# Graph convolution with LayerNorm on one core: the LayerNorm's centring and scaling move from GpSimd to ScalarE, and start, root and tail are reordered

## The chip, the cores and the metric

The kernel runs on one core of one Trainium2 chip. The metric is the device time of one execution in microseconds (us). A core has TensorE (matmuls and transposes, into PSUM), VectorE, ScalarE, GpSimd, SyncE (here only a queue of transfers) and 16 DMA engines between HBM and SBUF. The engines run their own instruction lists in order and meet at semaphores.

## The reference

Eight graphs of 2048 nodes with 64 channels. `adj` is symmetric in pattern but not in values.

```python
Ws  = 0.5 * (W + swapaxes(W, -1, -2))          # W = adj, 8 x 2048 x 2048
A   = sigmoid(U @ U.T)                         # U: 2048 x 16, one A for all graphs
K   = Ws * A[None]
deg = maximum(K.sum(axis=-1), 1e-12)
d   = rsqrt(deg)
K   = K * d[:, :, None] * d[:, None, :]
z   = x + w_scale * einsum('bnm,bmc->bnc', K, x)
out = (z - mean(z)) / sqrt(var(z) + 1e-5)      # over the 64 channels
```

## The kernel before, in words

The node axis is cut into 16 tiles of 128 (`NT`), and these into 4 blocks of 4 tiles (`S`). K is symmetric, so of each graph ("batch" `b`) only the upper triangle of `adj` and of its transpose is loaded, packed by the host into 24 pieces (`PIECES`, lines 31 to 36): two for each of the first eight row tiles and one for each of the other eight, 1024 to 128 columns wide.

**SyncE's queue** (lines 196 to 215) loads for each piece the part of `adj` straight into its place in K and the part of the transpose into a ring `L` of `RING` words (lines 42 to 50); `RING_FREE[g]` is the number of pieces that must have been summed before the ring has room for piece g.

**VectorE** sets the order of the work (lines 405 to 424): per piece one sum K + L (`sum_piece`, line 296) and one product with A that also gives row sums (`times_a`, line 303), with small steps put between them by `extra` (line 393). Those are, per block, seven steps from the degree to the scaled x, `xs` (`scale_step`: row sums, `deg`, then after ScalarE's square root a reciprocal and one Newton step, then `xs`, line 340); the residual z = x + y dw of the batch before (line 348, 16 tiles behind piece 16) with the negated mean (line 358); and the variance of the batch before that (`deviation_step`, lines 363 and 309 to 318, from piece 7 on).

**TensorE** transposes tiles of K's upper triangle into PSUM `psM` (line 233, four tiles to a bank, four banks), so that the lower triangle ("mirrors") can be copied back, and forms y^T = sum over row tiles of xs^T K in `acc` (line 249): a "turn" is one row tile by one half of the columns, 32 turns a batch. `STAGES` (line 74) interleaves transposes of block I with turns of the block before it. y^T is drained by ScalarE in two halves into `yT` and transposed back into `psY` (line 259); the second half's transposes stand behind a turn of the next batch, which in turn waits for the copy of that half (line 241).

**ScalarE** (lines 483 to 528) forms A by sigmoid from 40 outer products of U that TensorE makes in four PSUM banks (line 432), then for each batch copies the mirrors out of PSUM with row sums (line 438; 15, 11, 7 and 3 of them in blocks 0 to 3), takes each block's root (line 450; block 2's behind all 7 mirrors), copies y (line 445: first half ahead of mirror 11 of block 0, second half behind mirror 14), and squares the centred z with row sums (line 455). It also issues the loads of U^T and x and the stores of the output.

**GpSimd** (lines 536 to 546) works on a whole batch at once: it subtracts the mean from z behind the residual, and multiplies with 1/std behind the variance's root, one 128x1024 instruction each.

After the loop (lines 417 to 424, 523 to 528) the last batch is normalised in two halves (`finish`), of which VectorE and ScalarE do the first entirely before the second.

## Time and profile before

| | us |
|---|---|
| median of 3 runs (lowest, highest) | 499.56 (498.45, 500.66) |
| the profiled execution's own time | 501.52 |
| its span, first to last instruction | 498.8 |
| busy: TensorE, VectorE, ScalarE, GpSimd | 416.4, 418.7, 225.8, 34.7 |
| mean granted TensorE clock | 0.93 |
| HBM read, written | 147.85 MB, 4.19 MB |

The trace is of one execution. An engine's busy time is the sum of its instructions; matmuls are pipelined, so that TensorE's is not time at its peak. In the views PE is TensorE, PEld its weight loads, DVE VectorE, ACT ScalarE, POOL GpSimd and SPq, ACTq the queues of transfers. L12 is line 12 of the kernel. Instructions of one engine may overlap by some tens of ns.

### The profile page before, as it was taken

What the parts mean: (1) busy time and instruction counts of PE and PEld (TensorE: products, weight loads), DVE (VectorE), ACT (ScalarE), POOL (GpSimd) and SP (SyncE); (2) the same over time, 40 slices, a digit from 0 to 9 for tenths busy, and PEclk for the clock granted to TensorE, in tenths of its full rate; (3) what the DMA queues carried; (4) which work ended last, traced back from release to release, by engine and by line L of the source; (5) the groups of instructions that cost most, each with busy time, mean ns of one, the idle gap of its engine ahead of it and who ended that gap; (6) DMA issues with size and microseconds to landing.
All of it is one profiled execution on the core that took longest, in us unless ns stands there. A gap on an engine that the chain in (4) does not pass through costs nothing.

```text
span 498.8 us, 7452 instructions
## 1 busy us (share of the span) xinstructions
PE 416.4 (83%) x2128; PEld 200.5 (40%) x2128; DVE 418.7 (84%) x1136; ACT 225.8 (45%) x931; POOL 34.7 (7%) x20
## 2 busy tenths in 40 slices
PE   2996978997899689987899688997899688997950
PEld 1664432543245333543245332543245332543320
DVE  0798879898999979997999979997899979993225
ACT  2677431553446343552446342652536343652532
POOL 0000000010010101010010101010010101010100
PEclk9999998998899899997899898997899998997995
DMA  7999989988899799897999799997999799860011
GB/s 279 405 388 390 340 296 389 386 309 314 302 380 320 292 373 387 309 338 276 341 383 310 299 368 380 332 346 263 353 382 316 291 370 398 312 226 1 0 43 43
DMA packets 58071, 152.54 MB, mean 306 GB/s; under 512 B 6576, under 2 KB 12720, under 8 KB 57904
## 3 DMA queue, kind: packets, MB, share of 16 engines
q1 hardware_dynamic: 55728, 143.16, 78.0%
q10 hardware_dynamic: 2304, 8.91, 4.5%
q8 instruction: 18, 0.29, 0.2%
q14 instruction: 21, 0.17, 0.1%
HBM read 147.85 MB, written 4.19 MB: 305 GB/s over the span
## 4 chain that ended last, share of the span: by engine, by line
DVE 46%; PE 31%; issue 9%; DMA 8%; ACT 5%; DVEq 0%
DVE K L296 18%; PE acc L249 17%; DVE K L303 16%; PE psM L233 8%; DMA L<-in_adj_t_dram 6%; DVE xz L348 5%; ACT low L438 4%; PE acc L224 3%; PE psY L224 2%; DMA low<-in_u_t_dram 2%; DVE xs L340 2%; ACT psY L468 1%; DVE nwt L312 1%; DVE inv L309 1%; PE psY L259 1%
## 5 line engine op out<-in xcount | busy, mean ns | idle before, releaser
L249 PE MATMUL acc<-K,xs 128*64 128x512 f32 x640 | 193.3, 619 | 3.5 <-issue 2.0
L303 DVE SCALAR_TENSOR_TENSOR K<-K,A 128x1024 f32<-128x1024 f32 (+4 forms) x192 | 195.7, 1022 | 0.0
L296 DVE TENSOR_TENSOR K<-K,L 128x1024 f32<-128x1024 f32 (+4 forms) x192 | 173.8, 908 | 15.8 <-DMA L<-in_adj_t_dram 15.4
L249 PE MATMUL acc<-low,xs 128*64 128x512 f32 x384 | 143.3, 697 | 43.9 <-DVE xs L340 43.9
L438 ACT ACTIVATE low<-psM 128x512 f32<-128x512 f32 x192 | 112.2, 596 | 96.6 <-PE psM L233 96.6
L233 PEld LDWEIGHTS psM<-ident,K 128*128 128x128 f32 x960 | 108.3, 145 | 76.2 <-issue 45.5
L233 PE MATMUL psM<-ident,K 128*128 128x128 f32 x960 | 129.4, 285 | 7.9 <-DVE K L303 6.4
L249 PEld LDWEIGHTS acc<-low,xs 128*64 128x64 f32 x384 | 35.9, 155 | 116.1 <-issue 63.4
L438 ACT ACTIVATE K<-psM 128x128 f32<-128x128 f32 (+2 forms) x96 | 36.1, 383 | 97.1 <-PE psM L233 96.4
L249 PEld LDWEIGHTS acc<-K,xs 128*64 128x64 f32 x640 | 49.7, 140 | 62.5 <-issue 59.1
L438 ACT ACTIVATION_READ_ACCUMULATOR low<-psM 128x1 f32 x192 | 39.1, 204 | 0.0
L348 DVE SCALAR_TENSOR_TENSOR xz<-psY,dw,xz 128x64 f32<-128x64 f32 x128 | 26.9, 280 | 9.5 <-PE psY L259 9.5
L545 POOL TENSOR_TENSOR xz<-xz,rstd 128x1024 f32<-128x1024 f32 x7 | 16.7, 2380 | 228.9 <-DVE rstd L318 228.9
L540 POOL TENSOR_TENSOR xz<-xz,nmean 128x1024 f32<-128x1024 f32 x7 | 17.3, 2476 | 209.8 <-DVE nmean L358 209.8
L224 PE MATMUL acc<-low 16*128 16x512 f32 (+2 forms) x40 | 23.6, 1071 | 9.5 <-DMA low<-in_u_t_dram 8.8
L309 DVE RECIPROCAL inv<-root 128x4 f32<-128x4 f32 x32 | 5.6, 175 | 27.1 <-ACT root L450 27.1
L455 ACT ACTIVATE psY<-xz 128x64 f32<-128x64 f32 x112 | 23.8, 212 | 0.0
L455 ACT ACTIVATION_READ_ACCUMULATOR psY<-xz 128x1 f32 x112 | 21.4, 191 | 0.0
L224 PE MATMUL psY<-low 16*128 16x512 f32 (+3 forms) x40 | 20.6, 944 | 0.0
L438 ACT ACTIVATION_READ_ACCUMULATOR K<-psM 128x1 f32 x96 | 19.1, 199 | 0.0
L432 ACT ACTIVATE A<-acc 128x512 f32<-128x512 f32 (+2 forms) x20 | 10.4, 564 | 13.3 <-PE psY L224 7.5
L224 PEld LDWEIGHTS acc<-low 16*128 16x128 f32 x40 | 9.1, 307 | 17.5 <-DMA low<-in_u_t_dram 8.8
(37 smaller groups left out, 145.3 us busy)
## 6 DMA issues: line engine op xcount, KB each, us to landing
K<-in_adj_dram SPq DMA_DIRECT2D x40, 448.0 KB, 6.2
L<-in_adj_t_dram SPq DMA_DIRECT2D x40, 448.0 KB, 5.6
K<-in_adj_dram SPq DMA_DIRECT2D x32, 512.0 KB, 5.9
L<-in_adj_t_dram SPq DMA_DIRECT2D x32, 512.0 KB, 4.6
K<-in_adj_dram SPq DMA_DIRECT2D x40, 384.0 KB, 5.1
L<-in_adj_t_dram SPq DMA_DIRECT2D x40, 384.0 KB, 5.6
K<-in_adj_dram SPq DMA_DIRECT2D x40, 320.0 KB, 5.7
L<-in_adj_t_dram SPq DMA_DIRECT2D x40, 320.0 KB, 5.9
```

Source lines behind the costliest of these rows:

```text
L224: nc.tensor.matmul(outer_bank[g][:, 0:n], UT[32 * g:32 * g + R, t * P:(t + 1) * P], UT[32 * g:32 * g + R, q0:q0 + n], start=True, stop=Tru ...
L233: last = nc.tensor.transpose(psM[:, g % S, r * P:(r + 1) * P], moving(I, J, r)[:, c * P:(c + 1) * P], ident[:, :])
L249: last = nc.tensor.matmul(acc[h * C:(h + 1) * C, m * SQ:(m + 1) * SQ], xs[:, I * S + r, :], moving(I, 2 * m + h, r), start=(I == 0 and r = ...
L296: nc.vector.tensor_tensor(row_piece(p), row_piece(p), ring_piece(b * NP + p), ALU.add).then_inc(sum_done, 1)
L303: nc.vector.scalar_tensor_tensor(row_piece(p), row_piece(p), 1.0, a_piece(p), ALU.mult, ALU.mult, accum_out=part[:, t, k:k + 1]).then_inc( ...
L309: nc.vector.reciprocal(r, root_in).then_inc(step, 1)
L348: return nc.vector.scalar_tensor_tensor(z, y_tile(t), dw[:, t:t + 1], z, ALU.mult, ALU.add, accum_out=zsum[:, t:t + 1])
L432: nc.scalar.activation(A[:, at:at + n], outer_bank[k % S][:, 0:n], ACT.Sigmoid).then_inc(a_ready, 1)
L438: nc.scalar.activation(to, psM[:, g % S, 0:n * P], ACT.Copy, accum_out=part[:, J * S + c, 2 + I:3 + I]).then_inc(k_low, 1)
L455: last = nc.scalar.activation(psY[:, t * C:(t + 1) * C], xz[:, b % 3, t, :], ACT.Square, accum_out=zsq[:, t:t + 1])
L540: nc.gpsimd.tensor_tensor(z, z, nmean[:, :].unsqueeze(2).to_broadcast([P, NT, C]), ALU.add).then_inc(centred, 1)
L545: nc.gpsimd.tensor_tensor(z, z, rstd[:, :].unsqueeze(2).to_broadcast([P, NT, C]), ALU.mult).then_inc(norm_done, 1)
```

## The change

- ScalarE's squares take z as it is and the negated mean as bias, so that z is never centred on its own.
- Behind the variance, VectorE makes `shift` = -mean/std as a sixth step, and ScalarE forms z rstd + shift in one Identity per tile, one tile behind each mirror from the 6th of block 0 (index 5) on, for 16 mirrors; the store follows the last. GpSimd's two instructions per batch are gone. VectorE normalises the last but one batch itself.
- Block 2's root stands behind its 5th mirror (index 4) and not behind its 7th.
- U^T is loaded first on SyncE's queue; x of batch 0 is loaded behind the 5th sigmoid, x of batch 1 at the end of batch 0. The outer products go through eight PSUM banks.
- The residuals of both halves of the last batch come ahead of the rest of its LayerNorm, and likewise both halves' squares; the first half of y is transposed behind the 6th of the last 8 turns.
- The ring has 3296 words; the LayerNorm's Newton step has scratch columns of its own.

```diff
-    RING = 3328
+    RING = 3296
+    NORMALISE_FROM = 5
@@ buffers
-        outer_bank = [acc[:, 0:SQ], acc[:, SQ:2 * SQ], psY[:, 0:SQ], psY[:, SQ:2 * SQ]]
+        outer_bank = [acc[:, 0:SQ], acc[:, SQ:2 * SQ], psY[:, 0:SQ], psY[:, SQ:2 * SQ]] + [psM[:, g, :] for g in range(S)]
+        NB = len(outer_bank)
@@ sync
-            sp.dma_start(wsc[:, :], w_scale.partition_broadcast(P)).then_inc(s_in, 16)
+            sp.dma_start(UT, u_t).then_inc(u_in, 16)
@@ tensor
-                if k >= S:
-                    pe.wait_ge(a_ready, k - S + 1)
+                if k >= NB:
+                    pe.wait_ge(a_ready, k - NB + 1)
...
-            stage(B, 0)
-            for m in range(2):
-                transpose_y(B - 1, m)
+            for n, (r, m) in enumerate(TURNS[S - 1]):
+                product(B - 1, S - 1, r, m)
+                if n == S + 1:
+                    transpose_y(B - 1, 0)
+            transpose_y(B - 1, 1)
@@ vector
+            def normalise_tile(b, t):
+                z = xz[:, b % 3, t, :]
+                return nc.vector.tensor_scalar(z, z, nmean[:, t:t + 1], rstd[:, t:t + 1], ALU.add, ALU.mult)
...
+                    else:
+                        dve.wait_ge(rstd_ready, b + 1)
+                        nc.vector.tensor_tensor(shift[:, :], nmean[:, :], rstd[:, :], ALU.mult).then_inc(shift_ready, 1)
...
-                if b >= 2 and 0 <= k < 5:
+                if b >= 2 and 0 <= k < 6:
                     deviation_step(b - 2, k)
...
+            dve.wait_ge(rstd_ready, B - 1)
+            for t in range(NT):
+                last = normalise_tile(B - 2, t)
+            last.then_inc(norm_done, 1)
+            for h in range(2):
+                last_residual(h)
             for h in range(2):
                 finish(h)
@@ scalar
             def squares(b, part_of):
-                act.wait_ge(centred, b + 1)
+                act.wait_ge(nmean_ready, b + 1)
...
+                                                bias=nmean[:, t:t + 1], accum_out=zsq[:, t:t + 1])
...
+            def normalise(b, n):
+                at = 1 * (n - NORMALISE_FROM)
+                if at not in range(NT):
+                    return
+                act.wait_ge(shift_ready, b + 1)
+                for t in range(at, min(at + 1, NT)):
+                    last = nc.scalar.activation(xz[:, b % 3, t, :], xz[:, b % 3, t, :], ACT.Identity,
+                                                bias=shift[:, t:t + 1], scale=rstd[:, t:t + 1])
+                if t == NT - 1:
+                    last.then_inc(norm_done, 1)
+                    store(b)
...
-            act.dma_start(UT, u_t).then_inc(u_in, 16)
-            load_x(0)
-            load_x(1)
+            act.dma_start(wsc[:, :], w_scale.partition_broadcast(P)).then_inc(s_in, 16)
             for k in range(NO):
                 sigmoid(k)
+                if k == S:
+                    load_x(0)
...
                     mirror(b, 0, J, c)
+                    if b >= 2:
+                        normalise(b - 2, CHUNK_BASE[0] + n)
                     if n == 7:
                         root_of_deg(b, 0)
...
                 for n, (J, c) in enumerate(CHUNKS[2]):
                     mirror(b, 2, J, c)
-                root_of_deg(b, 2)
+                    if n == 4:
+                        root_of_deg(b, 2)
+                    if b >= 2:
+                        normalise(b - 2, CHUNK_BASE[2] + n)
...
             for h in range(2):
-                finish(h)
+                last_squares(h)
+            for h in range(2):
+                last_root(h)
@@ gpsimd
-            for b in range(B - 1):
-                z = xz[:, b % 3, :, :]
-                pool.wait_ge(z_ready, b + 1)
-                pool.wait_ge(nmean_ready, b + 1)
-                nc.gpsimd.tensor_tensor(z, z, nmean[:, :].unsqueeze(2).to_broadcast([P, NT, C]),
-                                        ALU.add).then_inc(centred, 1)
-                pool.wait_ge(centred, b + 1)
-                pool.wait_ge(zsq_ready, b + 1)
-                pool.wait_ge(rstd_ready, b + 1)
-                nc.gpsimd.tensor_tensor(z, z, rstd[:, :].unsqueeze(2).to_broadcast([P, NT, C]),
-                                        ALU.mult).then_inc(norm_done, 1)
```

## Rows read from the trace of the kernel before

**Rows 1.** The page's busy table: busy us (share of the span) xinstructions.

```profile
PE 416.4 (83%) x2128; PEld 200.5 (40%) x2128; DVE 418.7 (84%) x1136; ACT 225.8 (45%) x931; POOL 34.7 (7%) x20
```

**Rows 2.** Windows: six batches, and the first loads; engines' busy us, then PEclk, DMA share, GB/s.

```profile
102.50:439.10 336.60, 294.01 (x1538) 137.51 (x1537) 312.54 (x834) 152.26 (x666) 29.61 (x12) 0.93 0.91 335
...
13.80:36.00 22.20, 22.20 (x69) 14.07 (x66) 20.07 (x29) 16.03 (x35) 0.00 (x0) 1.00 1.02 395
```

**Rows 3.** Timeline, last batches: start us, us, engine line op out<-in xcount [idle before <-releaser].

```profile
411.94 1.08 DVE L303 SCALAR_TENSOR_TENSOR K<-K,A 128x896 f32<-128x896 f32 x1
...
422.99 2.66 DVE L303 SCALAR_TENSOR_TENSOR K<-K,A 128x768 f32<-128x768 f32 x1
...
442.85 2.48 POOL L540 TENSOR_TENSOR xz<-xz,nmean 128x1024 f32<-128x1024 f32 x1 [18.02 <-DVE nmean L358]
...
443.49 2.79 DVE L303 SCALAR_TENSOR_TENSOR K<-K,A 128x896 f32<-128x896 f32 x1
```

**Rows 4.** Timeline, block 2's root in the last batch.

```profile
404.20 0.60 ACT L438 ACTIVATE low<-psM 128x512 f32<-128x512 f32 x1
...
405.34 0.22 ACT L450 ACTIVATE root<-deg 128x4 f32<-128x4 f32 x1
...
405.59 0.18 DVE L309 RECIPROCAL inv<-root 128x4 f32<-128x4 f32 x1 [1.99 <-ACT root L450]
```

**Rows 5.** Timeline, last batch, from the variance to the residual.

```profile
417.87 0.17 DVE L363 TENSOR_SCALAR var<-zsq 128x16 f32<-128x16 f32 x1
...
420.64 3.61 PE L249 MATMUL acc<-low,xs 128*64 128x512 f32 x8
...
425.65 1.94 PE L249 MATMUL acc<-low,xs 128*64 128x512 f32 x8
...
436.73 0.60 ACT L445 COPY yT<-acc 128x512 f32<-128x512 f32 x1
...
438.44 0.66 PE L259 MATMUL psY<-ident,yT 128*128 128x128 f32 x4
...
439.13 0.28 DVE L348 SCALAR_TENSOR_TENSOR xz<-psY,dw,xz 128x64 f32<-128x64 f32 x1 [0.29 <-PE psY L259]
```

**Rows 6.** Timeline, the same stretch of the batch before it.

```profile
362.67 0.17 DVE L363 TENSOR_SCALAR var<-zsq 128x16 f32<-128x16 f32 x1
...
381.56 0.66 PE L259 MATMUL psY<-ident,yT 128*128 128x128 f32 x4
...
383.00 0.28 DVE L348 SCALAR_TENSOR_TENSOR xz<-psY,dw,xz 128x64 f32<-128x64 f32 x1
```

**Rows 7.** Groups by line: busy us, mean ns of one, idle before it.

```profile
L455 ACT ACTIVATE psY<-xz 128x64 f32<-128x64 f32 x112 | 23.8, 212 | 0.0
...
L450 ACT ACT_TABLE_LOAD x1 | 1.3, 1283 | 0.0
```

**Rows 8.** Timeline, squares of the last batch's first half.

```profile
483.23 0.30 ACT L468 ACTIVATE psY<-xz,nmean 128x64 f32<-128x64 f32 x1
483.47 0.19 ACT L468 ACTIVATION_READ_ACCUMULATOR psY<-xz,nmean 128x1 f32 x1
```

**Rows 9.** Timeline, the start and VectorE's waits in the first two batches.

```profile
8.81 1.22 PE L224 MATMUL acc<-low 16*128 16x512 f32 x2 [8.81 <-DMA low<-in_u_t_dram]
...
13.83 1.23 DVE L296 TENSOR_TENSOR K<-K,L 128x1024 f32<-128x1024 f32 x1 [7.08 <-DMA L<-in_adj_t_dram]
...
42.81 0.18 DVE L309 RECIPROCAL inv<-root 128x4 f32<-128x4 f32 x1 [1.78 <-ACT root L450]
...
67.98 1.23 DVE L296 TENSOR_TENSOR K<-K,L 128x1024 f32<-128x1024 f32 x1 [1.66 <-DMA L<-in_adj_t_dram]
```

**Rows 10.** Timeline, the tail.

```profile
476.58 0.59 ACT L445 COPY yT<-acc 128x512 f32<-128x512 f32 x1 [5.45 <-PE acc L249]
...
480.59 0.28 DVE L348 SCALAR_TENSOR_TENSOR xz<-psY,dw,xz 128x64 f32<-128x64 f32 x1 [8.55 <-PE psY L259]
...
494.45 1.87 DVE L390 TENSOR_SCALAR xz<-xz,nmean,rstd 128x64 f32<-128x64 f32 x8
```

More of the change, by code:

```diff
@@ L116, in graph_conv_norm @@
         root = sb("root", [P, NT])
-        inv = sb("inv", [P, NT])
-        nwt = sb("nwt", [P, NT])
+        inv = sb("inv", [P, 2, NT])
+        nwt = sb("nwt", [P, 2, NT])
         d = sb("d", [P, NT])
@@ L127, in graph_conv_norm @@
         rstd = sb("rstd", [P, NT])
+        shift = sb("shift", [P, NT])
         acc = ctx.enter_context(nc.psum_tensor("acc", [P, 2 * SQ], fp32))
@@ L182, in graph_conv_norm @@
         nmean_ready = sem("nmean_ready")
-        centred = sem("centred")
         zsq_ready = sem("zsq_ready")
@@ L188, in graph_conv_norm @@
         rstd_ready = sem("rstd_ready")
+        shift_ready = sem("shift_ready")
         norm_done = sem("norm_done")
@@ L231, in turn_tiles @@
                     pe.wait_ge(k_low, g - S + 1)
+                else:
+                    pe.wait_ge(a_ready, NO)
                 for r in range(turned(I, J, c)[1]):
@@ L238, in product @@
                 pe.wait_ge(xs_ready, b * S + I + 1)
-                if I == 0 and r == 0:
-                    if b:
-                        pe.wait_ge(yT_ready, 2 * (b - 1) + m + 1)
-                    else:
-                        pe.wait_ge(a_ready, NO)
+                if b and I == 0 and r == 0:
+                    pe.wait_ge(yT_ready, 2 * (b - 1) + m + 1)
                 pe.wait_ge(k_low, chunk_at(b, I, I, S - 1) + 1)
@@ L304, in times_a, with rsqrt_step @@
                                                accum_out=part[:, t, k:k + 1]).then_inc(k_up, 1)
-            def rsqrt_step(k, square, root_in, to, cols, done, step, at):
-                r, n = inv[:, cols], nwt[:, cols]
+            def rsqrt_step(k, own, square, root_in, to, cols, done, step, at):
+                r, n = inv[:, own, cols], nwt[:, own, cols]
                 if k == 0:
@@ L332, in scale_step @@
                         dve.wait_ge(root_ready, S * b + I + 1)
-                    rsqrt_step(k - 2, deg[:, cols], root[:, cols], d[:, cols], cols, deg_step, deg_step, at + 1)
+                    rsqrt_step(k - 2, 0, deg[:, cols], root[:, cols], d[:, cols], cols, deg_step, deg_step, at + 1)
                 else:
@@ L367, in deviation_step, with last_residual @@
                         dve.wait_ge(std_ready, b + 1)
-                    rsqrt_step(k - 1, var[:, :], zsum[:, :], rstd[:, :], slice(0, NT), rstd_ready, ln_step, 3 * b)
-            def finish(h):
+                    if k < 5:
+                        rsqrt_step(k - 1, 1, var[:, :], zsum[:, :], rstd[:, :], slice(0, NT), rstd_ready, ln_step, 3 * b)
+                    else:
+                        dve.wait_ge(rstd_ready, b + 1)
+                        nc.vector.tensor_tensor(shift[:, :], nmean[:, :], rstd[:, :], ALU.mult).then_inc(shift_ready, 1)
+            def last_residual(h):
                 cols, n = halves[h], B - 1 + h
@@ L380, in finish @@
                                         ALU.mult).then_inc(nmean_ready, 1)
+            def finish(h):
+                cols, n = halves[h], B - 1 + h
                 dve.wait_ge(zsq_ready, n + 1)
@@ L385, in finish @@
                 for k in range(4):
-                    rsqrt_step(k, var[:, cols], zsum[:, cols], rstd[:, cols], cols, rstd_ready, ln_step, 3 * n)
+                    rsqrt_step(k, 1, var[:, cols], zsum[:, cols], rstd[:, cols], cols, rstd_ready, ln_step, 3 * n)
                 dve.wait_ge(rstd_ready, n + 1)
                 for t in range(NT // 2 * h, NT // 2 * (h + 1)):
-                    z = xz[:, (B - 1) % 3, t, :]
-                    last = nc.vector.tensor_scalar(z, z, nmean[:, t:t + 1], rstd[:, t:t + 1], ALU.add, ALU.mult)
+                    last = normalise_tile(B - 1, t)
                 last.then_inc(last_done, 1)
@@ L431, in sigmoid @@
                 at = a_at[t] + q0 - t * P
-                nc.scalar.activation(A[:, at:at + n], outer_bank[k % S][:, 0:n], ACT.Sigmoid).then_inc(a_ready, 1)
+                nc.scalar.activation(A[:, at:at + n], outer_bank[k % NB][:, 0:n], ACT.Sigmoid).then_inc(a_ready, 1)
             def mirror(b, I, J, c):
@@ L462, in root_of_var, with last_squares @@
                 nc.scalar.activation(zsum[:, :], var[:, :], ACT.Sqrt).then_inc(std_ready, 1)
-            def finish(h):
+            def last_squares(h):
                 cols, n = halves[h], B - 1 + h
@@ L470, in finish, with last_root @@
                 last.then_inc(zsq_ready, 1)
+            def last_root(h):
+                cols, n = halves[h], B - 1 + h
                 act.wait_ge(var_ready, n + 1)
@@ L503, in _ @@
                     mirror(b, 1, J, c)
-                    if n == 0 and b >= 2:
-                        store(b - 2)
+                    if b >= 2:
+                        normalise(b - 2, CHUNK_BASE[1] + n)
                     if n == 8:
@@ L510, in _ @@
                     mirror(b, 2, J, c)
-                root_of_deg(b, 2)
+                    if n == 4:
+                        root_of_deg(b, 2)
+                    if b >= 2:
+                        normalise(b - 2, CHUNK_BASE[2] + n)
                 for n, (J, c) in enumerate(CHUNKS[3]):
                     mirror(b, 3, J, c)
+                    if b >= 2:
+                        normalise(b - 2, CHUNK_BASE[3] + n)
                 if b:
@@ L520, in _ @@
                         squares(b - 1, k)
-                if 2 <= b + 1 < B:
+                if b + 1 < B:
                     load_x(b + 1)
```

3 lines of the change are left out of this document (1 added, 2 removed).

## The prediction

> **What bounds the kernel now.** I read the page's busy table first, then the windows, then the chain of waits, then the timelines of the last two full batches. The reader is to see in the table [rows 1] that VectorE is the busiest engine, 418.7 of 498.8 us. The six batches between the second and the last residual of the loop take 336.6 us, 56.1 us each, with VectorE busy 312.5 (93%), TensorE 294.0 (87%), ScalarE 152.3 (45%), GpSimd 29.6 (9%) and the DMA share at 0.91 [rows 2]. Three resources are thus within a few us of one another, and what one stops costing another may keep.
>
> The timeline shows why VectorE is so busy. A product with A of 128x896 takes 1.08 us undisturbed; when GpSimd's centring runs (2.48 us from 442.85) the same instruction takes 2.79, and a 128x768 one takes 2.66 beside the normalising [rows 3]. That is 1.71 us for the first; for the second at least 2.66 - 1.08 = 1.58, and as its twin is shorter still I take 1.71 too. There are 13 such (7 centrings, 6 normalisings in the loop). VectorE's other big idle is the reciprocal of block 2, which waits 1.99 us for ScalarE's root [rows 4]; such a wait stands in each of the six batches, and none is under 1.9.
>
> The batch falls into two stretches. From the variance (line 363) to the residual it was 439.13 - 417.87 = 21.3 us in the last batch [rows 5] and 383.00 - 362.67 = 20.3 in the one before [rows 6]; the mean of the six is 20.85. In it TensorE runs without a gap that VectorE causes, and its last y transposes start 18.9 us after the variance (381.56) or 20.6 (438.44). The residual may start 0.69 us after them (439.13 - 438.44). So this stretch is bound by TensorE or within 0.75 us of it (383.00 against 381.56 + 0.69). The difference of 1.7 us between the two batches is TensorE's clock: eight matmuls took 3.61 us at 420.64 where eight take 1.94 at full clock at 425.65 [rows 5]; it fell so in two of the six. From the residual to the next variance (35.3 us on the mean) VectorE sets the pace.
>
> **The change, part by part.**
>
> *GpSimd's centring goes.* Its stall is in the VectorE stretch: 1.71 us per batch, six times, and once more in the tail. Bounds: 0 (if a transfer or TensorE takes it) and 1.71; I take 1.71, since TensorE waits for xs there.
>
> *GpSimd's normalising goes.* Its stall is in the TensorE stretch. VectorE alone would do the stretch in 20.3 - 1.71 + 0.2 (the new shift product, by the spacing of its neighbours) = 18.8 us, but the y transposes are ready only at 19.6 or 21.3. What is late next is TensorE, so by itself this gives 20.3 to 19.6 in four batches and nothing in two.
>
> *ScalarE normalises a tile behind each of mirrors 5 to 20.* The price of one: a Square without bias takes 212 ns [rows 7]; with a bias from SBUF it takes 300, and its follower starts 0.24 us after it [rows 8]. The Identity has bias and scale, so one more of these 0.09: 0.33 us each. Bounds from the same rows: 0.15 (no cost for either operand) and 0.43 (nothing overlaps). Most are covered: ScalarE is idle for half of the batch. Not covered are those behind mirrors 11 to 14, which run back to back ahead of the copy of y's second half (436.73) [rows 5]; TensorE's next product waits for that copy, and the y transposes stand behind the product. Four times 0.33 = 1.3 us late (0.6 to 1.7). The two tiles behind mirrors 6 and 7 make block 0's root 0.66 late as well, but VectorE reaches the residual from there no later than TensorE. So the stretch becomes 18.9 + 1.3 + 0.7 = 20.9 or 22.6; with four and two batches as now 21.5 on the mean, 0.6 longer than before. The squares with a bias add 16 times 0.09 = 1.4 us to ScalarE in a stretch where it then idles for over 3 us: nothing.
>
> The Trainium skill ("ScalarE: Activation LUTs", What ACT_TABLE_LOAD costs) says that each [128,1] pointer operand adds about 93 ns to an ACTIVATE, which speaks against moving this work to ScalarE. The trace agrees for one operand (212 to 300 ns) [rows 7, 8] and has no instruction with two.
>
> *Block 2's root behind its 5th mirror, not its 7th.* The two mirrors that it no longer waits for take 405.34 - 404.20 = 1.14 us [rows 4]. VectorE waits 1.99 there, so all of it counts: 1.14 per batch (0 to 1.14). The wait behind a ring transfer just ahead of it (0.6) may go too, but the root absorbs that. In the tail TensorE is behind by itself and this gives nothing.
>
> *The ring of 3296 words.* Pieces are multiples of 128 words, so one slot of 128 is lost and not 32 words: 25 fit, not 26. Followed through lines 44 to 50, in a steady batch the loads for pieces 0, 1, 8, 16 and 21 may go out later than now, those for 2, 3 and 17 earlier. Now piece 2 has to wait until piece 0 of its own batch is summed. I take 0 and bound it by -0.6 and +1.66 us a batch (the largest wait for a transfer in the loop) [rows 9].
>
> Per batch: -1.71 - 1.14 + 0.6 = -2.25; six batches: -13.5 us.
>
> *The start.* U^T now arrives at 8.81 us, beside two loads of x; VectorE's first sum is at 13.83 [rows 9]. Loads run at 395 GB/s and share 1.02 from there to 36 us [rows 2], so what counts is bytes: one x (0.5 MB) less ahead is 1.3 us. U^T alone at the head of its queue lets TensorE begin some 3 us earlier, and eight banks take away its waits for ScalarE; block 0's transposes then wait for VectorE and not for A, and VectorE's wait of 1.78 us for the first root shrinks; as the transfers have little in hand there I take half, 0.9. In batch 1 the waits for transfers (1.66 and two small ones, 2.5 in all) lose 2.5 less the 1.3 of the x moved there: 1.2. Sum 3.4, bounds 0 and 8 (5 us of earlier first sum and all waits).
>
> *The tail.* 1.7 for the last centring. y's first half is drained at 476.58 and its residual starts at 480.59, behind four products of the other half (3.3 us); two of them are ahead of it now: 1.6, less 0.3 since ScalarE's copy now stands behind a store that waits for VectorE's 16 normalisings (16 x 0.23 = 3.7 us by the last of rows 10): 1.3. Then the two halves, now 15.7 us one after the other (480.59 to 496.3) [rows 10]: 2.0 for a residual and mean, two lots of squares of 2.65 (8 at a spacing of 0.33: 0.24 to the read of the sum [rows 8] and 0.09 from there), 0.4 for the roots, 3.0 for half 0's steps and tiles, 3.1 for half 1's = 13.8, 1.9 less. Sum 4.9; bounds 2 and 7.
>
> Together 3.4 + 13.5 + 4.9 = 21.8 us off the profiled execution, whose span of 498.8 lies in a time of 501.52. The median of the runs shown is 499.56, 0.4% lower; the same 21.8 off it gives 477.8 us.
>
> **Rivals.**
>
> 1. *VectorE keeps the whole gain.* TensorE idles 3 to 5 us a batch for xs; if less idling also holds its clock up, the TensorE stretch shortens with VectorE's. Then each batch gives 2 x 1.71 + 1.14 = 4.56, six 27.4 and not 13.5: 463.9 us. Against it: rows 5 and 6, where the stretch has no wait for VectorE. Chance 0.14.
>
> 2. *The clock falls in the wrong place.* Which stretch is slow changes from batch to batch now. If it is the one ahead of the y transposes in all six and not in two, 4 x 1.67 = 6.7 us come back: 484.5. Chance 0.17.
>
> 3. *The ring.* If the smaller ring leaves VectorE one wait like that of 67.98 in each batch, 6 x 1.66 = 10 us: 487.8. For it: a DMA share of 0.91 in batches of 56.1 is 51.2 us of transfers in what I make 53.9. Against: the lead of pieces 2 and 3 grows. Chance 0.17.
>
> 4. *The change doesn't do what it says*: the long products with A are not GpSimd's doing, or ScalarE's reads disturb VectorE alike. Then 1.71 stays in every batch and the tail: 489.8. Against: every long one begins while GpSimd is at work, and none does beside ScalarE's squares. Chance 0.03.
>
> 5. *Slower than before: Identity and Sqrt in different tables.* A table load takes 1283 ns [rows 7]. Identity behind mirror 5, root 0, Identity again, root 1, Identity: five switches a batch, of which 4.6 would be on the path (root 1 has some slack), 5.9 us; six batches 35: 513 us. It decides from four switches a batch on (6 x 4 x 1.28 = 31, more than the gain). Against it: Copy and Square already run between roots with two loads in the whole run. Chance 0.03.
>
> The Trainium skill (same page, Table sets: the hidden batching unit) says that cheap functions, identity named among them, are in every set, so no switch at all, and that one costs 2.66 us with its drain, by which rival 5 would end near 550. The trace shows this for Copy and Square only.
>
> **How the numbers follow.** The forecast has 0.45 with a range of its own of 472 to 483; 0.01 is left for no change at all. Leaving out rivals 4 and 5 and the outer part of rival 1 gives 467 to 488 for 8 in 10. A measurement of this kernel tells about 0.5% (2.5 us) from no change. Faster: all but rival 5 and the remainder, 0.95; same 0.02 (the remainder and the edge of rival 4); slower 0.03.
>
> **What would show it.** Centring: no product with A above 1.3 us, and 33 us or less from the residual to the next variance. Root: block 2's reciprocal waits about 1 us. ScalarE's tiles: Identities 0.33 us apart; the copy of y's second half begins 18.5 or 20.2 us after the variance, and VectorE now waits over 1 us for the y transposes at each residual. If that wait is absent, rival 1 holds. Waits for transfers of over 1 us per batch mean rival 3; table loads beyond two mean rival 5. Start: first sum near 9 to 12 us, first residual near 99. Tail: 55 us or less from the last loop residual to the end.

## The result and the profile after

The kernel after takes 469.85 us (median of 4 runs, 469.56 to 471.38), the kernel before 499.41 on the same chip (4 runs, 498.45 to 500.66): a ratio of 0.944 (95% interval 0.940 to 0.949), 29.6 us less. The forecast was 477.8 with a range of 467 to 488: direction and range hold, and the gain was over a third larger than its 21.8 us. Profiled, after took 469.86 us with a span of 468.1, against 501.52 and 498.8. The ratios of the experiments leave out runs over 1.5% slower than the fastest of their kernel; two versions (ScalarE's tiles out of the way of y's copy, and the start's loads as before) have two such runs in six, which their medians include, and their traces are each of one of these.

The page's busy table of after answers to [rows 1], the windows to [rows 2]: first the six batches from residual to residual, then the 6.2 us from the moment TensorE gets block 1's xs, in the last of the six, in the batch behind it, and in the third.

```profile
PE 387.9 (83%) x2128; PEld 192.5 (41%) x2128; DVE 401.2 (86%) x1158; ACT 262.7 (56%) x1027; POOL 0.7 (0%) x6
```

```profile
99.96:416.32 316.36, 277.36 (x1543) 132.48 (x1540) 293.04 (x841) 188.15 (x759) 0.00 (x0) 0.98 0.96 358
...
375.50:381.70 6.20, 6.20 (x37) 3.27 (x38) 5.79 (x13) 2.17 (x9) 0.00 (x0) 1.00 1.02 398
427.80:434.00 6.20, 6.15 (x37) 3.22 (x38) 1.10 (x7) 2.12 (x9) 0.00 (x0) 1.00 0.01 3
...
217.00:223.20 6.20, 6.18 (x23) 2.09 (x23) 4.49 (x11) 1.31 (x6) 0.00 (x0) 0.72 0.99 352
```

The six batches take 316.4 us instead of 336.6, 52.7 each. VectorE is busy 19.5 us less (293.0 for 312.5: six times two stalls of 1.71, less the new product), and idle for 23.3 us, almost as long as before (24.1). What it waits for has changed. These are its waits in the six batches (line, releaser: us in total, times, longest), of before and then of after:

```profile
DVE inv L309 <- ACT root L450: 16.1, 8, 3.2
DVE K L296 <- DMA L<-in_adj_t_dram: 4.1, 7, 1.1
DVE xz L348 <- PE psY L259: 0.7, 2, 0.3
```

```profile
DVE K L301 <- DMA L<-in_adj_t_dram: 11.8, 15, 1.6
DVE inv L314 <- ACT root L471: 6.0, 6, 1.2
DVE xz L353 <- PE psY L262: 2.1, 3, 1.0
```

So the roots gave 10.1 us back, and transfers took 7.7 of it and TensorE's y transposes 1.4. The six waits for roots that are left are all for block 0's root (0.53 to 1.17 us), behind mirrors that now have tiles between them; block 2's, 15 of the 16.1 us before, is waited for in none of the six. Each half of a batch, from the starts of the instructions named in [rows 5, 6], means of six:

| stretch | before | forecast | after |
|---|---|---|---|
| residual to variance | 35.3 | 32.4 | 31.7 |
| variance to residual | 20.8 | 21.5 | 21.1 |

VectorE's timeline of the last full batch shows it: the first three lines answer to [rows 3, 4], the others to [rows 5].

```profile
368.32 1.08 DVE L308 SCALAR_TENSOR_TENSOR K<-K,A 128x896 f32<-128x896 f32 x1
...
377.71 1.23 DVE L301 TENSOR_TENSOR K<-K,L 128x1024 f32<-128x1024 f32 x1 [0.37 <-DMA L<-in_adj_t_dram]
...
382.57 0.17 DVE L314 RECIPROCAL inv<-root 128x4 f32<-128x4 f32 x1
...
394.85 0.17 DVE L372 TENSOR_SCALAR var<-zsq 128x16 f32<-128x16 f32 x1
...
405.55 0.18 DVE L314 RECIPROCAL inv<-root 128x4 f32<-128x4 f32 x1 [0.94 <-ACT root L471]
...
414.17 1.09 DVE L301 TENSOR_TENSOR K<-K,L 128x896 f32<-128x896 f32 x1 [1.59 <-DMA L<-in_adj_t_dram]
...
416.32 0.28 DVE L353 SCALAR_TENSOR_TENSOR xz<-psY,dw,xz 128x64 f32<-128x64 f32 x1
```

The product behind the residual takes 1.08 us instead of 2.79; block 2's reciprocal doesn't wait at all (its root is in hand at 382.1); block 0's waits 0.94; and in this batch a transfer and not TensorE is what the residual waits for in the end.

The price on ScalarE is in its timeline ahead of the copy of y's second half, and in TensorE's behind it:

```profile
412.10 0.43 ACT L488 ACTIVATE xz<-xz,shift,rstd 128x64 f32<-128x64 f32 x1
412.44 0.59 ACT L459 ACTIVATE low<-psM 128x512 f32<-128x512 f32 x1
...
413.00 0.44 ACT L488 ACTIVATE xz<-xz,shift,rstd 128x64 f32<-128x64 f32 x1
413.34 0.58 ACT L466 COPY yT<-acc 128x512 f32<-128x512 f32 x1
```

```profile
411.35 1.08 PE L252 MATMUL acc<-K,xs 128*64 128x512 f32 x4
414.02 1.08 PE L252 MATMUL acc<-K,xs 128*64 128x512 f32 x4 [1.59 <-issue]
415.03 0.66 PE L262 MATMUL psY<-ident,yT 128*128 128x128 f32 x4
```

An Identity lasts 0.43 us, but what comes behind it starts 0.34 after it (412.44 - 412.10). The copy starts 18.49 us after the variance and the transposes 20.18: 1.3 us later than the 18.9 of before, as forecast. With the 0.69 from there the stretch is 20.87 us, which it is within 0.03 in four of the six batches; the other two have 21.4 through transfers.

The Trainium skill ("ScalarE: Activation LUTs", What ACT_TABLE_LOAD costs) puts 93 ns on each [128,1] operand and an overlap of as much between neighbours. The traces agree on both. These are groups of the trace of after (busy us, mean ns of one): the squares, with one such operand, 307 ns where [rows 7] have 212 without; the Identities, with two, 433, where those of the run with the centring back on GpSimd, with one, have 343.

```profile
L488 ACT ACTIVATE xz<-xz,shift,rstd 128x64 f32<-128x64 f32 x96 | 41.6, 433 | 0.0
...
L476 ACT ACTIVATE psY<-xz,nmean 128x64 f32<-128x64 f32 x112 | 34.4, 307 | 0.0
```

**What the forecast doesn't have.** The windows of before that answer to the two last ones above (behind block 1's xs, three batches), and TensorE's timeline at the second of them:

```profile
339.80:346.00 6.20, 6.15 (x18) 2.35 (x20) 5.73 (x13) 1.42 (x6) 0.00 (x0) 0.53 0.57 198
396.20:402.40 6.20, 6.17 (x23) 2.35 (x23) 5.57 (x13) 1.43 (x6) 0.00 (x0) 0.72 0.60 201
452.30:458.50 6.20, 6.13 (x18) 2.35 (x20) 1.12 (x8) 1.43 (x6) 0.00 (x0) 0.52 0.01 3
```

```profile
396.23 0.64 PE L249 MATMUL acc<-low,xs 128*64 128x512 f32 x1 [3.96 <-DVE xs L340]
...
396.71 0.90 PE L249 MATMUL acc<-low,xs 128*64 128x512 f32 x1
...
399.02 1.12 PE L249 MATMUL acc<-low,xs 128*64 128x512 f32 x1
```

Here is the same place of after:

```profile
375.50 0.64 PE L252 MATMUL acc<-low,xs 128*64 128x512 f32 x1 [1.51 <-DVE xs L345]
...
375.98 0.59 PE L252 MATMUL acc<-low,xs 128*64 128x512 f32 x1
```

Before, TensorE idles 3.2 to 5.0 us for these xs in each of the six batches and the one behind them, and no such window has the full clock (0.52 or 0.53 of 2.4 GHz in three; 0.72, a window with both levels, in four). After, it idles 1.5 to 2.1 us, and six of the seven windows have 1.00; the one at 217.00, behind a wait of 2.03 us, has 0.72. From the start of these products to block 2's root it is 405.34 - 396.23 = 9.1 us before (10.3 or 10.4 where the window has 0.52 or 0.53) and 381.89 - 375.50 = 6.4 after. The forecast took 1.14 of these 2.7 us, for the two mirrors; the other 1.6 is the clock: in the one batch of after with 0.72 it is 8.03 us, 1.64 more than in the others with the same work. That a clock follows from how busy the engine has been is what the Trainium skill says too ("TensorE: Matmul & The Clock Gate", Part 1, What's actually happening). The experiments test whether it costs time here.

The tail, copy of y's first half (ScalarE), its transposes, first residual and last instruction, against [rows 10]:

```profile
450.37 0.59 ACT L466 COPY yT<-acc 128x512 f32<-128x512 f32 x1 [5.09 <-PE acc L252]
```

```profile
451.01 0.66 PE L262 MATMUL psY<-ident,yT 128*128 128x128 f32 x4
```

```profile
451.70 0.28 DVE L353 SCALAR_TENSOR_TENSOR xz<-psY,dw,xz 128x64 f32<-128x64 f32 x1 [1.81 <-PE psY L262]
...
463.67 1.88 DVE L358 TENSOR_SCALAR xz<-xz,nmean,rstd 128x64 f32<-128x64 f32 x8
```

### The profile page after: what moved, and what is told of

It reads as the page before. It is cut to its first block, busy times and chain, and to the rows that moved or that the text cites. A ratio compares the mean times of both kernels' runs of the same rounds, so it can differ in the third digit from the quotient of the medians.

```text
span 468.1 us, 7545 instructions
## 1 busy us (share of the span) xinstructions
PE 387.9 (83%) x2128; PEld 192.5 (41%) x2128; DVE 401.2 (86%) x1158; ACT 262.7 (56%) x1027; POOL 0.7 (0%) x6
## 4 chain that ended last, share of the span: by engine, by line
DVE 45%; PE 24%; DMA 19%; issue 5%; ACT 4%; SPq 1%; ACTq 0%; DVEq 0%
DMA L<-in_adj_t_dram 19%; DVE K L301 17%; DVE K L308 16%; PE acc L252 14%; PE psM L239 9%; DVE xz L353 5%; ACT low L459 2%; DVE xz L358 2%; DVE xs L345 1%; PE psY L262 1%; ACT psY L476 1%; DVE nwt L317 1%; DVE inv L314 1%; ACT psY L502 1%; DVE deg L333 1%
## 5 line engine op out<-in xcount | busy, mean ns | idle before, releaser
L308 DVE SCALAR_TENSOR_TENSOR K<-K,A 128x1024 f32<-128x1024 f32 (+4 forms) x192 | 173.3, 906 | 0.0
L252 PE MATMUL acc<-low,xs 128*64 128x512 f32 x384 | 126.1, 625 | 26.4 <-DVE xs L345 26.4
L239 PE MATMUL psM<-ident,K 128*128 128x128 f32 x960 | 125.3, 280 | 20.9 <-DVE K L308 19.4
L488 ACT ACTIVATE xz<-xz,shift,rstd 128x64 f32<-128x64 f32 x96 | 41.6, 433 | 0.0
L476 ACT ACTIVATE psY<-xz,nmean 128x64 f32<-128x64 f32 x112 | 34.4, 307 | 0.0
L476 ACT ACTIVATION_READ_ACCUMULATOR psY<-xz,nmean 128x1 f32 x112 | 21.8, 194 | 0.0
L228 PE MATMUL acc<-low 16*128 16x512 f32 (+1 forms) x20 | 10.2, 1004 | 7.6 <-DMA low<-in_u_t_dram 7.6
L308 DVE DVE_READ_ACCUMULATOR K<-K,A 128x1 f32 x192 | 15.6, 81 | 0.0
L466 ACT COPY yT<-acc 128x512 f32<-128x512 f32 x16 | 9.3, 584 | 7.7 <-PE acc L252 7.7
L345 DVE TENSOR_TENSOR xs<-xz,d 128x256 f32<-128x256 f32 x32 | 13.4, 420 | 0.1
L228 PE MATMUL psM<-low 16*128 16x512 f32 (+3 forms) x40 | 12.3, 961 | 0.0
```

Source lines behind the costliest of these rows:

```text
L228: nc.tensor.matmul(outer_bank[k % NB][:, 0:n], UT[32 * g:32 * g + R, t * P:(t + 1) * P], UT[32 * g:32 * g + R, q0:q0 + n], start=True, sto ...
L239: last = nc.tensor.transpose(psM[:, g % S, r * P:(r + 1) * P], moving(I, J, r)[:, c * P:(c + 1) * P], ident[:, :])
L252: last = nc.tensor.matmul(acc[h * C:(h + 1) * C, m * SQ:(m + 1) * SQ], xs[:, I * S + r, :], moving(I, 2 * m + h, r), start=(I == 0 and r = ...
L308: nc.vector.scalar_tensor_tensor(row_piece(p), row_piece(p), 1.0, a_piece(p), ALU.mult, ALU.mult, accum_out=part[:, t, k:k + 1]).then_inc( ...
L345: nc.vector.tensor_tensor(xs[:, cols, :], xz[:, b % 3, cols, :], d[:, cols].unsqueeze(2).to_broadcast([P, S, C]), ALU.mult).then_inc(xs_re ...
L476: last = nc.scalar.activation(psY[:, t * C:(t + 1) * C], xz[:, b % 3, t, :], ACT.Square, bias=nmean[:, t:t + 1], accum_out=zsq[:, t:t + 1])
```

## The experiments

Theory A: the forecast's mechanisms, and with them a clock that stays up since TensorE idles less for xs. Theory B: the forecast's mechanisms alone, with other sizes. Ratios are to the kernel before in the same job, with 95% intervals; "of before" or "of after" says what a kernel is an edit of. Two kernels are compared by their ratios; a span in brackets behind such a difference combines both intervals.

**The clock alone.** Of before: 24 transposes of the identity at the head of block 2's stage, where TensorE waits for block 1's xs.

```diff
+                if b < B and I == 2:
+                    g = chunk_at(b, 2, 2, 1)
+                    pe.wait_ge(k_low, g - S + 1)
+                    for i in range(24):
+                        nc.tensor.transpose(psM[:, g % S, i % S * P:(i % S + 1) * P], ident[:, :], ident[:, :])
```

> The kernel before with 24 transposes of the identity added at the head of each batch's block-2 stage, where TensorE idles 3 to 5 us for xs of block 1. Nothing else changes; GpSimd still stalls VectorE. Theory A (part of the gain is TensorE's clock: after that idling it ran at half speed in the stretch to block 2's root, 0.52 to 0.72 granted, and in the kernel after it does not): with the idling filled the clock holds, block 2's root comes 1 to 1.6 us earlier, six batches give 6 to 9 us and the tail 1.7: 489 to 492 us, and the wait of block 2's reciprocal is about 1 us, not 2 to 3.2. Theory B (the clock falls anyway, the extra gain is ScalarE's or the ring's): 499 us or a little more.

488.29 us, 0.983 (0.976 to 0.989). TensorE's timeline, then VectorE's waits in the six batches:

```profile
384.65 2.84 PE L272 MATMUL psM<-ident 128*128 128x128 f32 x24
387.95 0.64 PE L249 MATMUL acc<-low,xs 128*64 128x512 f32 x1 [0.46 <-DVE xs L345]
...
388.43 0.59 PE L249 MATMUL acc<-low,xs 128*64 128x512 f32 x1
```

```profile
DVE K L301 <- DMA L<-in_adj_t_dram: 9.8, 13, 1.8
DVE inv L314 <- ACT root L455: 1.9, 4, 1.1
```

Work that computes nothing makes the kernel some 8.6 us faster: the waits for roots go from 16.1 to 1.9 us, and transfers take 5.7 of it. From these products to block 2's root it is 7.53 or 7.54 us in all seven batches, which is the 6.4 of after and the two mirrors, and all seven windows have 1.00. With the long products still in place the clock is thus a cause of its own. It is not simply added to the root's move: both end the same wait, and transfers then cap what they give.

**Centring back on GpSimd.** Of after:

```diff
-                act.wait_ge(nmean_ready, b + 1)
+                act.wait_ge(centred, b + 1)
...
-                                                bias=nmean[:, t:t + 1], accum_out=zsq[:, t:t + 1])
+                                                accum_out=zsq[:, t:t + 1])
...
-                                                bias=shift[:, t:t + 1], scale=rstd[:, t:t + 1])
+                                                scale=rstd[:, t:t + 1])
...
+            for b in range(B - 1):
...
+                nc.gpsimd.tensor_tensor(z, z, nmean[:, :].unsqueeze(2).to_broadcast([P, NT, C]),
+                                        ALU.add).then_inc(centred, 1)
```

> The kernel after with the centring back on GpSimd (squares without bias, Identity with scale alone). Theory A: VectorE is stalled 1.71 us in each of seven places, TensorE idles longer for xs of block 1 and its clock falls there again (up to 1.6 us per batch and 1.7 in the tail), while some of the waits for transfers (2 us a batch) hide it: 483 to 490 us. Theory B (no coupling with the clock): 7 x 1.71 = 12 us less what the waits for transfers take, 476 to 482 us, with the clock at 1.00 behind xs of block 1.

483.55 us, 0.976 (0.967 to 0.984), 15.6 us slower than after (10.7 to 20.5). Seven stalls of 1.71 are 12.0 us, so that the rest isn't clear of the noise by the times alone. VectorE's product and GpSimd's centring in two timelines, and VectorE's wait for roots in the six batches:

```profile
102.75 2.79 DVE L309 SCALAR_TENSOR_TENSOR K<-K,A 128x896 f32<-128x896 f32 x1
```

```profile
102.13 2.47 POOL L588 TENSOR_TENSOR xz<-xz,nmean 128x1024 f32<-128x1024 f32 x1 [100.66 <-DVE nmean L368]
```

```profile
DVE inv L315 <- ACT root L473: 11.0, 10, 1.8
```

The waits for roots are back at 11.0 us, with the root still behind the 5th mirror: the stall delays xs, TensorE idles 3.2 to 3.9 us for them, and in four of the six batches the window behind has 0.56 to 0.72. In these four VectorE waits 1.3 to 1.8 us for block 2's root; in the two where the clock stays at 1.00, behind the same 3.2 us, it doesn't wait for it. So such a wait doesn't bring the clock down each time, and where it does the root is late. The time is in theory A's range.

**Scaling back on GpSimd.** Of after; the addition of -mean/std is left out for six batches, and the store follows block 1's first mirror.

```diff
-                        normalise(b - 2, CHUNK_BASE[0] + n)
...
+            for b in range(B - 2):
...
+                nc.gpsimd.tensor_tensor(z, z, rstd[:, :].unsqueeze(2).to_broadcast([P, NT, C]),
+                                        ALU.mult).then_inc(norm_done, 1)
```

> The kernel after with the scaling by 1/std back on GpSimd as one instruction per batch; it leaves out adding the negated mean times 1/std for the first six batches. ScalarE has no Identities, so the copy of y's second half is 1.3 us earlier. Theory A (that stretch is bound by TensorE and the copy behind it): from the variance to the residual VectorE then needs about 20.3 us against 20.9 to 21.4 now, so the stall of 1.71 us costs nothing and the kernel is as fast as the one after or up to 5 us faster: 465 to 470 us. Theory B (each stall of VectorE counts in full): 6 x 1.71 = 10 us slower, 480 us.

472.85 us, 0.951 (0.945 to 0.957), some 3 us slower than after (-0.3 to 7), between the two expectations. From variance to residual it takes 21.2 us on the mean, as in after (21.1): this stall lies beside TensorE, as the forecast had it. So in this stretch ScalarE's tiles gain nothing against GpSimd's scaling; where the 3 us come from instead isn't settled. A candidate is the clock: behind block 1's xs, for which TensorE idles 1.9 to 3.1 us, three of the six windows and the last batch's have 0.72 to 0.76, where after has one, and the mean clock of its four runs is 0.957 to 0.963, where after has 0.971 to 0.975.

**Block 2's root behind its 7th mirror again**, and beside it **after once more**:

```diff
-                    if n == 4:
-                        root_of_deg(b, 2)
...
+                root_of_deg(b, 2)
```

> The kernel after with block 2's root behind the 7th mirror again. Block 2's reciprocal has 0.5 us in hand behind the root now, so of the 1.14 us of two mirrors 0.6 to 0.7 would be a wait in each of six batches: 473 to 474 us (Theory A). Theory B (transfers bind there and would take it): 470 us.

> The kernel after, unchanged, as the yardstick for the three beside it on the same chip. All theories: a ratio to the kernel before of 0.944 (0.940 to 0.948).

471.53 us, 0.949 (0.942 to 0.956), and after 470.49, 0.944 (0.940 to 0.948), as at first. The root's move is worth 2.5 us by the ratios (-1.6 to 6.6), which isn't clear of nothing and lies below the 6.8 of my sum. The trace has the size: the root stands 7.5 us behind the products instead of 6.4, as priced, but with the clock up VectorE waits for it 0.6 us only, in four of the six batches.

**ScalarE's tiles out of the way of y's copy:** two behind each of block 1's first eight mirrors.

```diff
-    NORMALISE_FROM = 5
+    NORMALISE_FROM = 15
...
-                at = 1 * (n - NORMALISE_FROM)
+                at = 2 * (n - NORMALISE_FROM)
...
-                for t in range(at, min(at + 1, NT)):
+                for t in range(at, min(at + 2, NT)):
```

> The kernel after with ScalarE's 16 Identities two behind each of the first eight mirrors of block 1 in place of one behind each of 16 mirrors from block 0's 6th on; the copy of y's second half then has none ahead of it. Theory A (the four tiles ahead of that copy cost 1.3 us of path in every batch): the copy begins 17.2 us after the variance and not 18.5, the product behind it waits 0.3 us and not 1.6, the stretch from variance to residual is 19.6 to 20.0 us and not 20.9 to 21.4; six batches give 6 to 8 us, 462 to 464 where the kernel after has 470. Theory B (loads bind: transfer waits of VectorE grow by what TensorE gives back): 468 to 470 with over 3 us of transfer waits per batch.

481.46 us, 0.961 (0.956 to 0.967): slower than after, and neither theory had that. The stretch of y's copy did shrink, to 19.6 us in two batches. But the tiles and the store now stand ahead of block 1's root. VectorE's reciprocal, and TensorE's next products:

```profile
434.95 0.18 DVE L314 RECIPROCAL inv<-root 128x4 f32<-128x4 f32 x1 [1.30 <-ACT root L471]
```

```profile
437.88 1.12 PE L252 MATMUL acc<-low,xs 128*64 128x512 f32 x1 [3.72 <-DVE xs L345]
```

TensorE idles 3.72 us again, and the 6.2 us behind it have a granted clock of 0.58.

**The ring of 3328 words in after**, in space that `shift` and the LayerNorm's scratch give up by sharing `var`'s and `zsq`'s:

```diff
-    RING = 3296
+    RING = 3328
...
-        nwt = sb("nwt", [P, 2, NT])
+        nwt_deg = sb("nwt", [P, NT])
...
-        shift = sb("shift", [P, NT])
+        shift = var
...
-                r, n = inv[:, own, cols], nwt[:, own, cols]
+                r, n = inv[:, own, cols], (zsq if own else nwt_deg)[:, cols]
```

> The kernel after with the ring of 3328 words again (shift and the LayerNorm's second scratch are laid over var and zsq to make room; no work is added or left out). Theory A (the smaller ring costs nothing, since the earlier loads of pieces 2 and 3 make up for the later ones): 469 to 472 us, and the wait at piece 2 of each batch is back at 0.4 to 0.6 us. Theory B (the lost slot is what the larger waits for transfers in the kernel after come from): 464 to 467 us, with transfer waits under 1 us per batch.

474.60 us, 0.951 (0.947 to 0.955). It is some 3.5 us slower than after (3.8 by the repeat beside it, 1.1 to 6.5), which both theories missed: the smaller ring is neither neutral nor a loss. VectorE waits less for transfers (8.2 us for 11.8) and more for roots (9.8 for 6.0) and y (5.0 for 2.1). That trace is of the fastest of the six runs. In it the clock is at the lower level ahead of y in two batches, which have 22.5 us from variance to residual, and at the same places VectorE waits 2.6 and 2.5 us for block 0's root; the other five runs have a mean clock of 0.961 to 0.965, where this one has 0.975 and the six of after's repeat 0.970 to 0.978. So the loss goes with the clock. Why a ring with one slot more would bring that isn't settled, and what the shared tiles do wasn't tried apart.

**The start's loads as before**, eight banks kept:

```diff
-            sp.dma_start(UT, u_t).then_inc(u_in, 16)
+            sp.dma_start(wsc[:, :], w_scale.partition_broadcast(P)).then_inc(s_in, 16)
...
-            act.dma_start(wsc[:, :], w_scale.partition_broadcast(P)).then_inc(s_in, 16)
+            act.dma_start(UT, u_t).then_inc(u_in, 16)
+            load_x(0)
+            load_x(1)
...
-                if k == S:
-                    load_x(0)
...
-                if b + 1 < B:
+                if 2 <= b + 1 < B:
                     load_x(b + 1)
```

> The kernel after with the loads of the start as before: U^T and x of batches 0 and 1 first on ScalarE's queue, w_scale on SyncE's; the eight banks stay. Theory A (bytes ahead of the first pieces count, 1.3 us for one x, and what is gained at the first sum is lost again as loads run saturated): first sum at 13 to 14 us instead of 10.2, first residual 1 to 2.5 us later, 471 to 472.5 us. Theory B (the 3.6 us of the earlier first sum stay): 473.5 us.

471.58 us, 0.943 (0.939 to 0.948): the same as after within 3 us, though the first sum is at 13.5 again and not at 10.2. The residual of the first batch is at 101.11, 1.2 us later than in after, and the whole time doesn't show that.

**The tail as before:**

```diff
-                if n == S + 1:
-                    transpose_y(B - 1, 0)
-            transpose_y(B - 1, 1)
+            for m in range(2):
+                transpose_y(B - 1, m)
...
             for h in range(2):
                 last_residual(h)
-            for h in range(2):
                 finish(h)
...
             for h in range(2):
                 last_squares(h)
-            for h in range(2):
                 last_root(h)
```

> The kernel after with the tail's order as before: y's first half transposed behind all eight turns, and the last batch's two halves one after the other. Theory A (the reordering is worth 4.5 us: 2.7 from copy to first residual, 1.8 in the halves): 474 to 475 us. Theory B (part of the shorter tail came from the clock and the stall only, as was forecast 3.2): 473 us.

473.82 us, 0.953 (0.948 to 0.959): the order of the tail is worth some 4.6 us (1.3 to 7.9), where I had 3.2 for it (1.3 and 1.9).

**Tiles at places where neither copy nor root stands behind them**, then the same with 8 to 10 transposes of the identity at TensorE's three idle places:

```diff
-    NORMALISE_FROM = 5
+    NORMALISE_AT = {n: (n - 5, n - 4) for n in range(5, 11)}
+    NORMALISE_AT.update({n: (n - 9, n - 8) for n in range(15, 19)})
+    NORMALISE_AT[25] = (10, NT)
...
-                at = 1 * (n - NORMALISE_FROM)
-                if at not in range(NT):
+                if n not in NORMALISE_AT:
                     return
...
-                for t in range(at, min(at + 1, NT)):
+                for t in range(*NORMALISE_AT[n]):
```

> The kernel after with the 16 Identities placed by the waits of the two placements tried: one behind each of mirrors 6 to 11 of block 0 (none ahead of the copy of y's second half), one behind each of the first four of block 1, and six behind the last mirror of block 1, where ScalarE then idles 4 us (none ahead of a root that VectorE waits for). Theory A (a tile costs its 0.33 us only where a root or the copy of y stands behind it): the stretch from variance to residual is 19.6 to 20.3 us as with all tiles in block 1, the one from residual to variance 31 to 32 as in the kernel after; 1 us per batch less, 463 to 466 us. Theory B (whatever shortens the first stretch makes TensorE or the loads late in the second, so that a batch stays at 52.5 us): 469 to 472 us.

> The run before with TensorE's three idle places of a batch filled by transposes of the identity (8 ahead of block 1's products, 10 ahead of block 2's, 10 ahead of the next block 0's transposes; 1.0 to 1.2 us each where it idles 1.2 to 2.7). Theory A (the clock still falls in one or two batches of the kernel after, for 1.7 us each): no half-speed groups in the loop, 1 to 4 us less than the run before. Theory B (the fillers push real work back as much): the same or 1 to 3 us more.

475.24 us, 0.955 (0.951 to 0.959), and 473.43, 0.951 (0.947 to 0.956): both slower than after. The copy's 1.3 us is gone (19.9 us from variance to residual in two batches), but transfers don't keep up. VectorE's waits for them in the six batches of the one, TensorE's timeline in it, and the waits of the other:

```profile
DVE K L303 <- DMA L<-in_adj_t_dram: 15.3, 13, 2.7
```

```profile
284.95 6.33 PE L254 MATMUL acc<-low,xs 128*64 128x512 f32 x16 [4.04 <-DVE xs L347]
```

```profile
DVE K L314 <- DMA L<-in_adj_t_dram: 19.0, 19, 3.3
```

The late transfers make TensorE idle 4.04 us for xs, and 16 products then take 6.33 us, where the same 16 take 3.65 us at full clock in three of after's last four batches (5.29 in the other, behind a wait of 2.23). With the filler the clock is up (0.99 in the six batches) and 19.0 us of waits for transfers remain. So the 1.3 us by which the copy is late in after seem to cost little, since transfers would take them otherwise; that is read from these traces.

**The kernel after with that filler:**

```diff
+            def fill(g, n):
+                pe.wait_ge(k_low, g - S + 1)
+                for i in range(n):
+                    nc.tensor.transpose(psM[:, g % S, i % S * P:(i % S + 1) * P], ident[:, :], ident[:, :])
...
+                if b and I == 0:
+                    fill(b * NCH, 10)
+                if I == 2:
+                    fill(chunk_at(b, 2, 2, 1), 8)
...
+                    if I == 3 and kind == "turn" and b + 1 < B:
+                        fill((b + 1) * NCH, 10)
```

> The kernel after, with 28 transposes of the identity a batch put into the three places where TensorE idles (10 ahead of each batch's first tiles, 8 at the head of block 2's stage, 10 ahead of block 3's turns); the banks are overwritten before ScalarE reads them. Theory A (after the change TensorE's clock holds by itself, granted 0.98 in the six batches; what is left is the chain TensorE, copy of y, residual and the transfers at a share of 0.96): no gain, 468 to 473 us, ratio to the kernel after within 0.7%. Theory B (the clock still takes 1 us a batch in some executions): 462 to 466 us.

466.34 us (465.85 to 468.42), 0.935 (0.932 to 0.939), 0.9% below after: the fastest version here, just above what theory B had. Its window of the six batches, and TensorE behind the filler:

```profile
99.62:414.87 315.25, 291.87 (x1704) 148.89 (x1703) 293.72 (x842) 187.78 (x756) 0.00 (x0) 1.00 0.96 359
```

```profile
371.99 1.09 PE L269 MATMUL psM<-ident 128*128 128x128 f32 x8
374.52 0.64 PE L252 MATMUL acc<-low,xs 128*64 128x512 f32 x1 [1.44 <-DVE xs L356]
```

So after still lost some 4 us (1.6 to 6.9) with the clock. The mean over the six batches hardly shows it (0.98), but the first trace has three stretches of some 4 us at the lower level, behind 126, 218 and 283 us; the trace of its repeat has 21.9 and 22.5 us from variance to residual in two batches. The mean clock is 0.984 to 0.990 in all seven runs with the filler, and 0.970 to 0.978 in the ten of after.

## Why the prediction was right, and where its sizes were off

| term, us | forecast | traces |
|---|---|---|
| start to first residual in [rows 2] | -3.4 | -2.6 |
| six batches | -13.5 | -20.2 |
| of these, residual to variance | -17.1 | -21.8 |
| of these, variance to residual | +3.6 | +1.5 |
| tail | -4.9 | -7.9 |
| sum | -21.8 | -30.7 |

- **Centring, -1.71 a batch: right.** No product with A is long, and putting the centring back costs 15.6 us. That this is more than its stalls (12.0) is within the noise; the trace shows what would make it so, the lower clock and the later root in four of six batches.
- **Normalising, nothing: right.** The stretch is bound by TensorE and the copy. I also expected VectorE to wait over 1 us for the y transposes at each residual, and took its absence for a sign of rival 1. It waits so 2.1 us in all. But the stretch is no shorter for it: VectorE's slack goes into earlier waits, 0.94 us for block 0's root and 1.59 for a transfer in the batch shown.
- **Identities at 0.33 us, copy 1.3 late: right**, and with it the 20.9 us. The two batches that I put at 22.6 didn't occur in this trace: the half-speed products ahead of y, two in six before, were none in six after. That is 2.1 of the 3.6 us given back, and partly luck: the repeat of after has one batch of 22.5 and one of 21.9.
- **Root 2, -1.14: the step that failed.** I priced two mirrors. The span from xs to the root shrank by 2.7 us, 1.6 of it clock, and the wait of 2 to 3 us is gone, with transfers in its place. The root's move by itself measured 2.5 us in all, not clear of nothing, and not 6.8: "VectorE waits 1.99 there, so all of it counts" fails, since most of that wait was TensorE at the lower clock, and with the clock up 0.6 us of it is left even behind seven mirrors. The clock behind block 1's xs was the missing term, which rival 1 named, but only for the stretch ahead of y, where it could do nothing below 20.9. Per batch this makes -3.6 and not -2.85.
- **Ring, 0: sign open in the sum, a small gain measured** (3.5 us, if the ring and not the shared tiles of that version is the cause). By the sign that I gave, over 1 us of waits for transfers a batch (here 2.0), rival 3 would hold. The sign was a bad one: these waits took the place of waits for roots, and with the larger ring they are fewer and the kernel slower.
- **Rival 2:** the clock did not fall ahead of y in this trace; in the repeat it did in one batch (22.5 us) and was low up to the variance of another (21.9), and with the larger ring it did in two. It is part of what the filler can still have gained.
- **Rivals 4 and 5:** no long product and two table loads in the whole run, the first with the sigmoids, the second at the first root.
- **Start, -3.4: the trace has -2.6**, but without the moved loads the time is the same within 3 us. Loads have no slack from there on (a DMA share of 0.96 in the six batches), so an earlier first sum buys little; what the eight banks gave wasn't tried apart.
- **Tail, -4.9: mis-sized.** Centring 1.7 and the halves 1.9 (15.7 to 463.67 + 1.88 - 451.70 = 13.85) as forecast. From the first half's copy to its residual it is 1.33 us instead of 4.01, 2.7 and not 1.3 less: the two products that are still ahead run beside the copy, and ScalarE's wait is for TensorE, not for the store. From the last block 1's xs to that copy it is 1.7 us less (452.37 to 476.58 is 24.2, 427.85 to 450.37 is 22.5), where the window behind these xs has 1.00 and not 0.52: the clock again, read from the traces.

Shown by experiment: the clock term (the filler, in both kernels), centring, the tail's order. The root's move isn't shown to be worth anything by itself. Argued from traces only: how these split the six batches' 20.2 us, as they overlap, and the clock's part in the tail.

## What to carry to other kernels

Where VectorE hands work to TensorE in turns, look at the granted clock just behind each of TensorE's waits, and not at its mean over the run: a wait there can be paid twice, though not in each batch, and each us that VectorE gains ahead of it may count for more than one. Transposes of the identity into a free bank in such waits (24 and 28 a batch) were worth 1.7% before and 0.9% after. When the sum of the waits stays equal (24.1 and 23.3 us here) while their releasers change, the next resource is already close, and moving the same work again, as three versions here did, loses.

## What was not expected of the hardware

- VectorE's product (two operands in SBUF) that starts 0.62 us into GpSimd's centring ends 0.94 us after it (105.54 and 104.60), near its own 1.08 (0.95 in [rows 3]), as if it were blocked until GpSimd has ended, rather than slowed. The Trainium skill says this of a port pair that the two share ("SBUF — State Buffer", SBUF: two separate sides); the trace agrees.
- With one slot less in the ring of transfers the kernel was 0.7% faster than the version with the larger ring and shared tiles.
- An instruction on ScalarE with two operands per partition lasts 433 ns for 64 columns, but delays its follower by 0.33 to 0.34 us only.
